# A ring of twelve supertiles, slot waits on the gather engine and indices loaded ahead in a graph network of six edge loops

## The chip, the cores and the metric

The kernel runs on one core of one Trainium2 chip. The metric is the device time of one execution in microseconds; the median of three runs before the change is 14382.22 us (14376.38 to 14383.3). The core has five engines: TensorE (PE, matmuls), VectorE (DVE), ScalarE (ACT), GpSimd (POOL, which issues the gathers here) and SyncE (SP, which issues the other transfers).

## The reference

A graph network of 12500 nodes with 32 features and 200000 edges that are sorted by their target `dst`. Four layers, each behind a layer norm and a relu, cut to what matters:

```python
# layer 0: three propagations
for _ in range(3):
    x = segment_sum(x[src], dst, N) / max(count, 1)
    final = final + x / 4
# layer 1: tensor product of x[src] with 9 edge numbers, summed over dst, mixed with W
# layer 2: attention over the edges of a target: softmax of q[dst].k[src], sum of v[src]
# layer 3: an edge MLP (32 -> 64 -> 256) gives weights of a product with x[src], summed over dst
```

Each layer gathers one row per edge by `src` and sums the edges' results by `dst`. So there are six loops over all edges: three propagations, the tensor product, attention and the edge convolution.

## The kernel before

The edges are cut into supertiles of 384 (three tiles of 128 edges, T = 3), four supertiles to a turn (U = 4), 131 turns (NI), 524 supertiles (S). The edges behind the last one are padding with a target that lies outside every window. As the edges are sorted, the targets of a supertile lie in a window of 64 nodes (W), and one sweep over the edges does.

For each supertile of a propagation: SP waits until the slot is free and loads the 384 indices (`load_idx`, L753 and L754); POOL waits for them and issues three gathers of 128 rows each from the node table in device memory (L844); ACT makes the three 128 x 64 one-hot matrices of the targets (L871 and L881); TensorE multiplies rows and one-hots into one 33 x 64 sum (L1028; the 33rd column of the rows is one and counts the edges); DVE adds the sum to the window of the accumulator (`add_window`, L386). Rows, one-hots and indices have a ring of U slots each. The slot is free when the matmul of the supertile four before is complete (the count `scattered`).

The last three loops have the same gather with other work behind it: DVE multiplies (L432) and TensorE sums (L1056) in the tensor product; attention forms products on DVE (L515) and messages (L559); the convolution runs the MLP on TensorE (L1167, L1175). There the slot is free when the product or the message that reads it is done (`prod_ready`, `msg_ready`), and SP loads further edge data for each supertile behind its indices.

What sets the order is the program of each engine, written out by hand, and counts that one engine raises and another waits for. Every engine has its own loop over the turns. In a loop's body the steps of neighbouring supertiles are skewed against each other (`back`).

Around each loop: SP stores the node table (L765, L769), DVE zeroes the accumulator (L359) and opens the windows (`open_windows`, L348 to L352, which counts `window_step`), and behind the loop TensorE turns the accumulator into rows (L1011). Before the change SP's index loads of a propagation begin right behind the table's store, whatever DVE is at.

```python
sp.wait_ge(p[slot_free], number(itg, u) + 1)                 # SP
sp.dma_start(idx[:, u, :], t["src"][...]).then_inc(p["idx_loaded"][u], 16)
pool.wait_ge(p["idx_loaded"][u], (w * NI + it + 1) * 16)     # POOL
```

Of the kernel before, what the change touches and what calls it, by code (L numbers as in the profile page):

```python
# [38 lines left out]
NI = -(-E // (ST * U))  # L39
S = NI * U  # L40
# [26 lines left out]
def back(here, before, u, skew):  # L67


    turn, slot = (here, u - skew) if u >= skew else (before, u - skew + U)  # L70
    return None if turn is None else (turn[0], turn[1], slot)


def sweeps(eng, n_sweeps, turn):


    with eng.Fori(0, n_sweeps) as w:
        turn((w * NI, 0), None)
        with eng.Fori(1, NI) as it:
            turn((w * NI + it, it), (w * NI + it - 1, it - 1))  # L80
        turn(None, (w * NI + NI - 1, NI - 1))


def number(itg, u):

    return itg * U + u


def build(nc, t):
    with ExitStack() as ctx:  # L90
# [22 lines left out]
        psum16 = psum[:, 3, 0:256].bitcast(BF16)  # L113
        kv_rows = peak[:, 0:NB * 2 * D].rearrange("p (b f) -> p b f", b=NB)
# [14 lines left out]
        idx = sb("idx", [P, U, T], I32)  # L129
# [82 lines left out]
        def sems(name, *more):  # L212
# [4 lines left out]
            for k in ("idx_loaded", "gathered") + tuple(m for m in more if m.endswith("_loaded")):  # L217
                p[k] = [sem(f"{name}_{k}{u}") for u in range(U)]
            return p
# [4 lines left out]
        prop = [sems(f"prop{k}", "agg_free") for k in range(3)]  # L224
# [43 lines left out]
        def _(dve):  # L268
# [58 lines left out]
            step(V.memset(rows[:, :, :, D:D + 1], 1.0))  # L327
# [33 lines left out]
            def windowed(p, turn):  # L361

                with dve.Fori(0, n_sweeps) as w:
                    open_windows(p, w)
                    turn((w * NI, 0), None)
                    with dve.Fori(1, NI) as it:
                        turn((w * NI + it, it), (w * NI + it - 1, it - 1))
                    turn(None, (w * NI + NI - 1, NI - 1))
                V.drain().then_inc(p["done"], 1)

            def window_column(it, u):
                return dve.value_load(off[0:1, bass.ds(it * U + u, 1)], min_val=0, max_val=NP)  # L372
# [7 lines left out]
            def add_window(p, k, source, credit, bank, itg, it, u):  # L380

                g = number(itg, u)
                window = acc[0:k, bass.ds(window_column(it, u), W)]
# [8 lines left out]
            for k in range(3):  # L392
# [6 lines left out]
                def turn(here, before):  # L399
                    for u in range(U):  # L400
                        if a := back(here, before, u, 1):
                            add_window(p, D + 1, "scattered", U, 0, *a)
                windowed(p, turn)
# [340 lines left out]
        def _(sp):  # L744
# [6 lines left out]
            def load_idx(p, slot_free, itg, it, u):  # L751

                sp.wait_ge(p[slot_free], number(itg, u) + 1)  # L753
                sp.dma_start(idx[:, u, :], t["src"][bass.ds(it * U + u, 1)].rearrange("a p t -> (a p) t")  # L754
                             ).then_inc(p["idx_loaded"][u], 16)

            def every_supertile(load):
                with sp.Fori(0, n_sweeps) as w:
                    with sp.Fori(0, NI) as it:
                        for u in range(U):  # L760
                            load(w * NI + it, it, u)

            for k in range(3):
                sp.wait_ge(node.sem, marks[f"prop{k}"])
                sp.dma_start(dram_nodes(tab[k]), flat(H)).then_inc(prop[k]["table_ready"], 16)  # L765
                every_supertile(lambda *a: load_idx(prop[k], "scattered", *a))
# [8 lines left out]
            every_supertile(tp_load)  # L775
# [8 lines left out]
            with sp.Fori(0, n_sweeps) as w:  # L784
                sp.wait_ge(at["window_step"], (w + 1) * WSTEPS)
                sp.nop(nofuse=True)
                with sp.Fori(0, NI) as it:
                    for u in range(U):
                        load_idx(at, "msg_ready", w * NI + it, it, u)
                        col = sp.value_load(off[0:1, bass.ds(it * U + u, 1)], min_val=0, max_val=NP)  # L790
                        for half, parts_of_q in ((slice(0, W), slice(0, 2 * D)), (slice(W, 2 * W), slice(2 * D, 3 * D))):
                            width = parts_of_q.stop - parts_of_q.start
                            sp.dma_start(qwin[half, u, 0:width], tab_q[bass.ds(col, W), parts_of_q]
                                         ).then_inc(at["qwin_loaded"][u], 16)
# [17 lines left out]
            def cv_load(itg, it, u):  # L812
                load_idx(cv, "msg_ready", itg, it, u)
# [4 lines left out]
            every_supertile(cv_load)  # L818
# [7 lines left out]
        def _(pool):  # L826
# [7 lines left out]
            for p, source, width in ((prop[0], tab[0], D), (prop[1], tab[1], D), (prop[2], tab[2], D),  # L834
                                     (tp, tab_tp, D), (at, tab_kv, 2 * D), (cv, tab_cv, D)):
# [15 lines left out]
        def _(act):  # L851
# [4 lines left out]
            def act_sweeps(p, turn):  # L856
                with act.Fori(0, n_sweeps) as w:
                    act.wait_ge(p["window_step"], (w + 1) * WSTEPS)
                    act.nop(nofuse=True)
                    turn((w * NI, 0), None)  # L860
                    with act.Fori(1, NI) as it:
                        turn((w * NI + it, it), (w * NI + it - 1, it - 1))
# [452 lines left out]
```

## Time and profile before

| | |
|---|---|
| timed runs, median of 3 | 14382.22 us |
| profiled execution, span | 16705.8 us (its own time beside it is not given) |
| granted TensorE clock | 1.000 |
| TensorE / VectorE / ScalarE / GpSimd busy | 9379.3 / 5506.3 / 6187.2 / 8989.0 us |
| gathers | 9432, of them 4716 in the propagations |
| index loads | 3144, 1.5 KB each |

The busy shares are means over six loops with different limits; a stage is read by itself. Times of rows are microseconds from the start of the span unless marked ns. What stands in brackets at the end of a row is the idle time of the engine before it and what ended it; "remote" there is a count raised by another engine that the trace can't name. TensorE's starts are recorded, its ends are modelled.

### The profile page before, as it was taken

Reading aid. Unit: us, or ns where it says so; the run is one execution under the profiler, and the core shown is the slowest. Engines: PE = TensorE matmul, PEld = TensorE weight load, DVE = VectorE, ACT = ScalarE, POOL = GpSimd, SP = SyncE. Lnnn points to the kernel's source line nnn. Section 1 sums busy time; section 2 is a strip of 40 time slices with the busy share of each in tenths; the row PEclk is TensorE's granted clock in tenths of the full one; section 3 lists DMA queues with packets and bytes.
Section 4 is the critical chain, followed back from the end, with each engine's and each line's share of the span. In section 5 each row is a group of like instructions: output and inputs, shape, how many; then the busy total and the mean of one; then the engine's idle time right before and its main releaser. Section 6 shows DMA issues by size and latency. Waiting matters only on the chain.

```text
span 16705.8 us, 245730 instructions
## 1 busy us (share of the span) xinstructions
PE 9379.3 (56%) x45784; PEld 6653.6 (40%) x45784; DVE 5506.3 (33%) x18632; ACT 6187.2 (37%) x19969; POOL 8989.0 (54%) x9439
## 2 busy tenths in 40 slices
PE   1111121111121111137777777888888879999999
PEld 1111121111121111126777676566666655555555
DVE  1000000000000000012222223555555558888886
ACT  2222222222222222222222222666666644444443
POOL 5666656666656666645555552444444435555553
DMA  1000000000000000001101011111111111111111
GB/s 20 11 11 11 11 10 15 11 11 11 11 13 11 11 11 11 11 13 13 13 13 13 13 13 22 18 18 18 18 18 18 18 22 20 19 20 20 19 20 17
DMA packets 1151607, 249.51 MB, mean 15 GB/s; under 512 B 982081, under 2 KB 1125005, under 8 KB 1150381
## 3 DMA queue, kind: packets, MB, share of 16 engines
q0 software_dynamic: 301824, 180.89, 7.1%
q1 hardware_dynamic: 849744, 68.15, 3.6%
q8 instruction: 20, 0.33, 0.0%
q14 instruction: 19, 0.15, 0.0%
HBM read 232.40 MB, written 15.67 MB: 15 GB/s over the span
## 4 chain that ended last, share of the span: by engine, by line
issue 27%; PE 27%; another core or an unknown queue 23%; DVE 8%; ACT 6%; DVEq 4%; POOL 2%; DMA 2%; SPq 1%; ACTq 1%; POOLq 0%
PE psum L1056 6%; PE psum L1123 5%; ACT dist L871 3%; DVE peak L686 3%; POOL rows L844 2%; PE psum L1141 2%; DVEq L372 2%; PE psum L1132 2%; PE psum L1097 2%; PE psum L1149 2%; PE psum L1011 1%; PE psum L1110 1%; PE psum L1113 1%; ACT onehot L881 1%
## 5 line engine op out<-in xcount | busy, mean ns | idle before, releaser
L844 POOL DMA_INDIRECT rows<-tab,idx x4716 | 4450.5, 944 | 2899.8 <-issue 1615.9
L1028 PE MATMUL psum<-onehot,rows 128*33 128x64 f32 x9432 | 1330.6, 312 | 5932.9 <-DMA rows<-tab,idx 3445.5
L1028 PEld LDWEIGHTS psum<-onehot,rows 128*33 128x33 f32 x9432 | 962.7, 167 | 6300.5 <-issue 4353.6
L881 ACT ACTIVATE onehot<-dist,one 128x192 f32<-128x192 f32 (+1 forms) x3144 | 1513.0, 481 | 5016.8 <-remote 3118.5
L386 DVE TENSOR_TENSOR acc<-acc,psum 33x64 f32 (+1 forms) x2620 | 555.1, 212 | 7660.7 <-remote 3991.6
L871 ACT ACTIVATE dist<-iota,rel 128x64 f32<-128x64 f32 x9432 | 2582.4, 338 | 486.5 <-DVE off L352 218.4
L844 POOL DMA_INDIRECT rows<-tab_kv,idx x1572 | 1484.5, 944 | 1927.0 <-DMA idx<-in_src 1581.7
L844 POOL DMA_INDIRECT rows<-tab_cv,idx x1572 | 1485.3, 945 | 1513.1 <-DMA idx<-in_src 1173.3
L844 POOL DMA_INDIRECT rows<-tab_tp,idx x1572 | 1564.6, 995 | 1223.4 <-DMA idx<-in_src 777.0
L1056 PE MATMUL psum<-onehot,peak 128*96 128x64 f32 x9432 | 1728.9, 368 | 461.1 <-issue 391.4
L1056 PEld LDWEIGHTS psum<-onehot,peak 128*96 128x96 f32 x9432 | 1587.6, 275 | 605.0 <-issue 541.4
L1175 PE MATMUL psum<-w,peak 65*128 65x256 f32 x3144 | 1534.7, 661 | 0.3 <-DVE msg L711 0.3
L1175 PEld LDWEIGHTS psum<-w,peak 65*128 65x128 f32 x3144 | 969.0, 328 | 807.7 <-issue 616.6
L695 DVE TENSOR_REDUCE onehot_t<-peak 128x144 f32<-128x1152 f32 x524 | 1164.0, 2221 | 0.0
L432 DVE TENSOR_TENSOR peak<-rows,sh 128x864 f32<-128x864 f32 x524 | 555.1, 1059 | 1583.2 <-remote 915.8
L494 DVE CUSTOM_DVE_ANT_0 psum<-psum,pen 128x384 f32<-128x384 f32 x1048 | 566.8, 583 | 952.1 <-PE psum L1149 811.4
L979 ACT ACTIVATE peak<-psum,b 64x384 f32<-64x384 f32 x524 | 301.4, 575 | 1548.2 <-PE psum L1167 1501.9
L914 ACT ACTIVATE pen<-psum 96x192 f32<-96x192 f32 x524 | 168.8, 322 | 1825.3 <-remote 1281.5
L1167 PE MATMUL psum<-peak,w 32*64 32x384 f32 x1048 | 805.5, 870 | 43.2 <-DMA peak<-in_feat 43.2
L1123 PE MATMUL psum<-mrep,onehot_t 128*128 128x4 f32 x3144 | 754.3, 357 | 104.9 <-issue 97.2
L1123 PEld LDWEIGHTS psum<-mrep,onehot_t 128*128 128x128 f32 x3144 | 708.9, 325 | 136.1 <-issue 116.0
L1149 PE MATMUL psum<-parts_t,pick 12*128 12x384 bf16 x1048 | 427.7, 509 | 253.7 <-ACT parts_t L958 243.5
(143 smaller groups left out, 11460.8 us busy)
## 6 DMA issues: line engine op xcount, KB each, us to landing
rows<-tab,idx POOLq DMA_INDIRECT x4716
idx<-in_src SPq DMA_DIRECT2D x3144, 1.5 KB
rows<-tab_tp,idx POOLq DMA_INDIRECT x1572
rows<-tab_kv,idx POOLq DMA_INDIRECT x1572
peak<-in_feat SPq DMA_DIRECT2D x524, 48.0 KB
rows<-tab_cv,idx POOLq DMA_INDIRECT x1572
sh<-in_sh SPq DMA_DIRECT2D x524, 13.5 KB
qwin<-tab_q SPq DMA_DIRECT2D x524, 8.0 KB
```

The lines of the kernel that those rows point to most:

```text
L386: V.tensor_tensor(window, window, psum[0:k, bank + u % 2, 0:W], ALU.add).then_inc(p["agg_free"], 1)
L494: ins = V.tensor_tensor_reduce(psum[:, 1 + k, 0:ST], psum[:, 1 + k, 0:ST], pen[:, u, :], 1.0, FLOOR, ALU.add, ALU.max, mloc[:, u % 2, k:k ...
L695: V.tensor_reduce(red[:, :, :], products.rearrange("p t (g i o) -> p (t g) o i", g=6, o=DH), AX, ALU.add).then_inc(cv["prod_step"], 1)
L844: pool.indirect_dma_start(rows[:, u, j, 0:width], None, source[:, :], bass.IndirectOffsetOnAxis(ap=idx[:, u, j:j + 1], axis=0)).then_inc(p ...
L871: ins = A.activation(dist[:, j * W:(j + 1) * W], iota[:, 0:W], ACT.Square, bias=rel[:, bass.ds(it * U + u, 1), j])
L881: A.activation(out, squares, ACT.Relu, bias=one[:, 0:1], scale=-1.0).then_inc(p["onehot_step"], 1)
L1028: ins = M.matmul(psum[0:D + 1, u % 2, 0:W], rows[:, u, j, 0:D + 1], onehot[:, u, j, 0:W], start=(j == 0), stop=(j == T - 1))
L1056: ins = M.matmul(psum[0:96, s % 2, c * W:(c + 1) * W], prod[:, s % 2, j, c * 96:(c + 1) * 96], onehot[:, s, j, 0:W], start=(j == 0), stop= ...
L1123: ins = M.matmul(psum[:, 6, j * HEADS:(j + 1) * HEADS], onehot_t[:, s, j * P:(j + 1) * P], mrep[:, s % 2, 0:D:DH], start=True, stop=True)
L1149: ins = M.matmul(psum[:, 1 + k, 0:ST], pick[:, k, :], parts_t[:, :], start=True, stop=True)
L1167: M.matmul(psum[0:MLP, 0, 0:ST], w1[:, :], feat[:, s, :], start=True, stop=True).then_inc(cv["hidden_ready"], 1)
L1175: ins = M.matmul(psum[:, 1 + 2 * (s % 2) + j // 2, j % 2 * 256:(j % 2 + 1) * 256], hidden[:, s % 2, j * P:(j + 1) * P], w2[:, :], start=Tr ...
```

## The change

Rows and one-hots of the propagations move into a part of the large buffer `peak` that is free then, with a ring of UP = 12 supertiles (`prop_rows`, `prop_onehot`). A turn of a propagation has twelve supertiles on every engine, and 44 turns (NIP). The number of supertiles is rounded up to a multiple of twelve, so all six loops have 528 supertiles; the other three keep turns of four, now 132.

SP no longer loads the indices of one supertile when its slot is free. It loads half a ring at once (six supertiles in a propagation, two in the other loops) as soon as the gathers that used that half have landed. In a propagation and in the other loops the first load waits for `window_step`. The wait for the free slot goes to POOL, ahead of each supertile's gathers; POOL waits for indices once per half.

The diff, cut to its core:

```diff
 U = 4
-NI = -(-E // (ST * U))
-S = NI * U
+UP = 12
+NIP = -(-E // (ST * UP))
+S = NIP * UP
+NI = S // U
+UH = U // 2
...
+        PROP0 = NB * D
+        prop_rows = peak[:, PROP0:PROP0 + UP * T * (D + 1)].rearrange("p (u t f) -> p u t f", u=UP, t=T)
+        PROP1 = PROP0 + UP * T * (D + 1)
+        prop_onehot = peak[:, PROP1:PROP1 + UP * T * W].rearrange("p (u t n) -> p u t n", u=UP, t=T)
...
-        idx = sb("idx", [P, U, T], I32)
+        idx = sb("idx", [P, UP, T], I32)
...
-            def load_idx(p, slot_free, itg, it, u):
-
-                sp.wait_ge(p[slot_free], number(itg, u) + 1)
-                sp.dma_start(idx[:, u, :], t["src"][bass.ds(it * U + u, 1)].rearrange("a p t -> (a p) t")
-                             ).then_inc(p["idx_loaded"][u], 16)
-
-            def every_supertile(load):
+            def load_idx(p, it, half, ring):
+                first, n = half * ring // 2, ring // 2
+                sp.dma_start(idx[:, first:first + n, :],
+                             t["src"][bass.ds(it * ring + first, n)].rearrange("a p t -> p a t")
+                             ).then_inc(p["idx_loaded"][half], 16)
+
+            def prop_indices(p):
                 with sp.Fori(0, n_sweeps) as w:
-                    with sp.Fori(0, NI) as it:
-                        for u in range(U):
-                            load(w * NI + it, it, u)
+                    sp.wait_ge(p["window_step"], (w + 1) * WSTEPS)
+                    sp.nop(nofuse=True)
+                    for half in range(2):
+                        load_idx(p, 0, half, UP)
+                    with sp.Fori(1, NIP) as it:
+                        for half in range(2):
+                            for pair in range(half * UP // 4, (half + 1) * UP // 4):
+                                sp.wait_ge(p["gathered"][pair], (w * NIP + it) * 32 * T)
+                            sp.nop(nofuse=True)
+                            load_idx(p, it, half, UP)
+
+            def every_supertile(p, load):
+                with sp.Fori(0, n_sweeps) as w:
+                    sp.wait_ge(p["window_step"], (w + 1) * WSTEPS)
+                    sp.nop(nofuse=True)
+                    for half in range(2):
+                        load_idx(p, 0, half, U)
+                        for u in range(half * UH, (half + 1) * UH):
+                            load(w * NI, 0, u)
+                    with sp.Fori(1, NI) as it:
+                        for half in range(2):
+                            for u in range(half * UH, (half + 1) * UH):
+                                sp.wait_ge(p["gathered"][u], (w * NI + it) * 16 * T)
+                            sp.nop(nofuse=True)
+                            load_idx(p, it, half, U)
+                            for u in range(half * UH, (half + 1) * UH):
+                                load(w * NI + it, it, u)
...
             def tp_load(itg, it, u):
-                load_idx(tp, "prod_ready", itg, it, u)
+                sp.wait_ge(tp["prod_ready"], number(itg, u) + 1)
...
+            for p, source in zip(prop, tab):
+                pool.wait_ge(p["table_ready"], 16)
+                with pool.Fori(0, n_sweeps) as w:
+                    with pool.Fori(0, NIP) as it:
+                        for u in range(UP):
+                            if u % (UP // 2) == 0:
+                                pool.wait_ge(p["idx_loaded"][2 * u // UP], (w * NIP + it + 1) * 16)
+                            pool.wait_ge(p["scattered"], number(w * NIP + it, u, UP) + 1)
+                            pool.nop(nofuse=True)
+                            for j in range(T):
+                                pool.indirect_dma_start(
+                                    prop_rows[:, u, j, 0:D], None, source[:, :],
+                                    bass.IndirectOffsetOnAxis(ap=idx[:, u, j:j + 1], axis=0)
+                                ).then_inc(p["gathered"][u // 2], 16)
...
-                            pool.wait_ge(p["idx_loaded"][u], (w * NI + it + 1) * 16)
+                            if u % UH == 0:
+                                pool.wait_ge(p["idx_loaded"][u // UH], (w * NI + it + 1) * 16)
+                            pool.wait_ge(p[slot_free], number(w * NI + it, u) + 1)
...
-                            g = number(a[0], a[2])
-                            pe.wait_ge(p["gathered"][u], (a[0] + 1) * 16 * T)
+                            g = number(a[0], a[2], UP)
+                            if u % 2 == 0:
+                                pe.wait_ge(p["gathered"][u // 2], (a[0] + 1) * 32 * T)
...
-                                ins = M.matmul(psum[0:D + 1, u % 2, 0:W], rows[:, u, j, 0:D + 1],
-                                               onehot[:, u, j, 0:W], start=(j == 0), stop=(j == T - 1))
+                                ins = M.matmul(psum[0:D + 1, u % 2, 0:W], prop_rows[:, u, j, :],
+                                               prop_onehot[:, u, j, :], start=(j == 0), stop=(j == T - 1))
```

What is left out here gives the same loops on ACT, DVE and TensorE a ring of twelve (`ring=UP`, `n=NIP`), and the attention and convolution loads the wait that `tp_load` shows.

## Rows read from the trace of the kernel before

**Rows 1.** Busy time by stage; us of the stretch, busy (instructions), clock, DMA share, GB/s.
```profile
core 0: us, PE busy (x) PEld busy (x) DVE busy (x) ACT busy (x) POOL busy (x), PEclk, DMA share, GB/s
58.00:2452.00 2394.00, 441.81 (x3132) 319.62 (x3132) 121.19 (x525) 670.72 (x2096) 1483.49 (x1572) 1.00 0.09 11
2518.00:4910.00 2392.00, 442.45 (x3138) 320.29 (x3138) 121.89 (x526) 670.80 (x2096) 1483.69 (x1572) 1.00 0.09 11
4974.00:7371.00 2397.00, 442.68 (x3138) 320.31 (x3138) 121.58 (x527) 670.52 (x2096) 1483.28 (x1572) 1.00 0.09 11
7468.00:10159.00 2691.00, 2106.02 (x12490) 1894.38 (x12490) 638.73 (x1040) 785.44 (x2603) 1564.45 (x1572) 1.00 0.10 13
10354.00:13570.00 3216.00, 2783.17 (x14605) 1945.97 (x14606) 1834.73 (x9900) 2036.81 (x6265) 1484.19 (x1572) 1.00 0.12 18
13718.00:16569.00 2851.00, 2698.45 (x7300) 1430.13 (x7300) 2387.87 (x5737) 1304.85 (x4707) 1484.99 (x1572) 1.00 0.15 20
```

**Rows 2.** The same view of the five stretches between the stages, their sum.
```profile
sum 570.00, PE 340.42 PEld 316.52 DVE 222.16 ACT 29.50 POOL 0.78; mean PE 68.08 PEld 63.30 DVE 44.43 ACT 5.90 POOL 0.16
```

**Rows 3.** Costliest groups, the propagations' gathers: busy, mean of one, idle before, releasers.
```profile
L844 POOL DMA_INDIRECT rows<-tab,idx x4716 | 4450.5, 944 | 2899.8 <-issue 1615.9 <-DMA idx<-in_src 1283.9
```

**Rows 4.** Timeline, POOL: first and last of 21 gathers; start, length, idle before.
```profile
2044.81 0.94 POOL L844 DMA_INDIRECT rows<-tab,idx  x1 [5.48 <-DMA idx<-in_src]
...
2069.76 0.94 POOL L844 DMA_INDIRECT rows<-tab,idx  x1 [0.31 <-issue]
```

**Rows 5.** Timeline of a propagation around a wait of POOL's.
```profile
1996.84 0.84 PE L1028 MATMUL psum<-onehot,rows 128*33 128x64 f32 x6 [2.99 <-DMA rows<-tab,idx]
...
2010.21 23.29 SPq L754 DMA_DIRECT2D idx<-in_src  x7
2010.25 0.21 DVE L386 TENSOR_TENSOR acc<-acc,psum 33x64 f32 x1 [11.70 <-remote]
...
2012.55 0.94 POOL L844 DMA_INDIRECT rows<-tab,idx  x1 [6.15 <-DMA idx<-in_src]
```

**Rows 6.** Waits, 200 to 2300 us: total us, times, longest.
```profile
DVE acc L386 <- remote: 1080.3, 108, 13.8
```

**Rows 7.** Timeline of TensorE in the tensor product.
```profile
8513.94 3.14 PE L1056 MATMUL psum<-onehot,peak 128*96 128x64 f32 x18 [0.87 <-ACT pen L914]
...
8517.78 3.14 PE L1056 MATMUL psum<-onehot,peak 128*96 128x64 f32 x18
...
8528.89 0.26 PE L1056 MATMUL psum<-onehot,peak 128*96 128x64 f32 x1 [0.32 <-issue]
8529.61 0.41 PE L1056 MATMUL psum<-onehot,peak 128*96 128x64 f32 x1 [0.45 <-issue]
```

**Rows 8.** Timeline of attention, POOL's and DVE's rows.
```profile
11609.59 0.95 POOL L844 DMA_INDIRECT rows<-tab_kv,idx  x1 [0.30 <-issue]
...
11612.98 0.25 DVE L515 TENSOR_TENSOR qk<-psum,rows 128x96 f32<-128x96 f32 x1
...
11618.69 0.25 DVE L515 TENSOR_TENSOR qk<-psum,rows 128x96 f32<-128x96 f32 x1
```

**Rows 9.** Timeline, start of the second propagation.
```profile
2515.06 10.56 DVE L359 MEMSET acc<- 33x12608 f32 x1 [2.57 <-issue]
2518.32 0.94 POOL L844 DMA_INDIRECT rows<-tab,idx  x1 [66.30 <-DMA idx<-in_src]
...
2528.09 0.43 DVE L352 TENSOR_SCALAR off<-start 128x524 int32<-128x524 f32 x1
```

**Rows 10.** DMA issues: count, KB each, median us to landing.
```profile
tab<-H SPq DMA_DIRECT2D x3, 1568.0 KB, 5.2
```

**Rows 11.** Timeline, start of the tensor product.
```profile
7467.74 0.42 DVE L352 TENSOR_SCALAR off<-start 128x524 int32<-128x524 f32 x1
7467.88 1.10 POOL L844 DMA_INDIRECT rows<-tab_tp,idx  x1 [97.06 <-DMA idx<-in_src]
```

More of the change, by code:

```diff
@@ L64, in inc, with back, sweeps, number @@
         self.n += 1
-def back(here, before, u, skew):
-    turn, slot = (here, u - skew) if u >= skew else (before, u - skew + U)
+def back(here, before, u, skew, ring=U):
+    turn, slot = (here, u - skew) if u >= skew else (before, u - skew + ring)
     return None if turn is None else (turn[0], turn[1], slot)
-def sweeps(eng, n_sweeps, turn):
+def sweeps(eng, n_sweeps, turn, n=NI):
     with eng.Fori(0, n_sweeps) as w:
[L78 to L86, printed above, removed]
+        turn((w * n, 0), None)
+        with eng.Fori(1, n) as it:
+            turn((w * n + it, it), (w * n + it - 1, it - 1))
+        turn(None, (w * n + n - 1, n - 1))
+def number(itg, u, ring=U):
+    return itg * ring + u
 def build(nc, t):
@@ L210, in build, with sems @@
         marks = {}
-        def sems(name, *more):
+        def sems(name, *more, slots=U):
             p = {k: sem(f"{name}_{k}") for k in
@@ L216, in sems @@
                  if not k.endswith("_loaded")}
-            for k in ("idx_loaded", "gathered") + tuple(m for m in more if m.endswith("_loaded")):
-                p[k] = [sem(f"{name}_{k}{u}") for u in range(U)]
+            p["idx_loaded"] = [sem(f"{name}_idx_loaded{h}") for h in range(2)]
+            for k in ("gathered",) + tuple(m for m in more if m.endswith("_loaded")):
+                p[k] = [sem(f"{name}_{k}{u}") for u in range(slots)]
             return p
-        prop = [sems(f"prop{k}", "agg_free") for k in range(3)]
+        prop = [sems(f"prop{k}", "agg_free", slots=UP // 2) for k in range(3)]
         tp = sems("tp", "agg_free", "sh_loaded", "prod_ready", "fold_copied", "folded")
@@ L326, in _ @@
             step(V.tensor_copy(ident16[:, :], ident[:, :]))
-            step(V.memset(rows[:, :, :, D:D + 1], 1.0))
+            step(V.memset(prop_rows[:, :, :, D:D + 1], 1.0))
             def bnf(x):
@@ L399, in turn @@
                 def turn(here, before):
-                    for u in range(U):
-                        if a := back(here, before, u, 1):
-                            add_window(p, D + 1, "scattered", U, 0, *a)
-                windowed(p, turn)
+                    for u in range(UP):
+                        if a := back(here, before, u, 1, UP):
+                            add_window(p, D + 1, "scattered", UP, 0, *a, ring=UP)
+                windowed(p, turn, NIP)
                 dve.wait_ge(p["table_ready"], 16)
@@ L894, in prop_turn @@
                 def prop_turn(here, before):
-                    for u in range(U):
-                        if a := back(here, before, u, 0):
-                            make_onehot(prop[k], *a)
-                act_sweeps(prop[k], prop_turn)
+                    for u in range(UP):
+                        if a := back(here, before, u, 0, UP):
+                            make_onehot(prop[k], *a, ring=UP)
+                act_sweeps(prop[k], prop_turn, NIP)
             deviation(1)
@@ L1017, in _ @@
                 p = prop[k]
[L1018 removed]
+                pe.sem_inc(p["scattered"], UP)
                 def turn(here, before):
[L1021 to L1024 removed]
+                    for u in range(UP):
+                        if a := back(here, before, u, 0, UP):
+                            g = number(a[0], a[2], UP)
+                            if u % 2 == 0:
+                                pe.wait_ge(p["gathered"][u // 2], (a[0] + 1) * 32 * T)
                             pe.wait_ge(p["onehot_step"], 2 * g + 3)
```

77 lines of the change are left out of this document (37 added, 40 removed).

## The prediction

> **What bounds the kernel now.** I read the stages first, because the page's shares average over six loops with different limits. The busy time by stage [rows 1] gives three propagations of 2394, 2392 and 2397 us, the tensor product 2691, attention 3216 and the edge convolution 2851, each of 524 supertiles; between them lie 570 us [rows 2], before the first gather 58, and after the last one 16705.8 - 16569 = 137. In a propagation no engine is near full: POOL is busy for 1483 of 2394 us.
>
> Next the gather line [rows 3]: 4716 gathers, 944 ns each, 1283.9 us of idle time ended by the transfer of the indices. That is the wait the change removes. What a gather costs when nothing holds it is read from a stretch without such a wait [rows 4]: 21 gathers start from 2044.81 to 2069.76, so 24.95 / 20 = 1.2475 us each, 3.743 a supertile. All 4716 at that pace are 5883 us; the propagations take 7183, so 1300 us are waits.
>
> Then I ask what the indices wait for [rows 5]. The matmul at 1996.84 lasts 0.84 us by the record, but DVE's add, which needs it, comes at 2010.25 after 11.70 us of idle time, and SP's index load, which waits for the same count, at 2010.21: both 12.5 us late. POOL has then used up its ring of four (4 x 3.743 = 15.0 us) and stands for 6.15. The waits name no engine here ("remote"): in 2100 us of one propagation, 108 of DVE's waits are of this kind, 1080.3 us [rows 6]. So the 1284 us come from late completions of TensorE's, not from the 2.34 us of an index load (2010.21 to 2012.55, [rows 5]): a slot's own round, an index load of 2.34, three gathers of 3.74, as long again as the load for the rows to land (an estimate from it) and the matmul's 0.84, is 9.3 us and fits into 15.0.
>
> **Are those late completions there when nothing is recorded?** All turns on this. The recorded span is 16705.8 us, the timed median 14382.2: 2324 us apart, and no other time of the recorded execution is given. If the late completions belong to the recording, the timed kernel runs at the stages' undisturbed pace. Propagations: 5883. Tensor product: TensorE's steady step is 8517.78 - 8513.94 = 3.84 us [rows 7], x 524 = 2012, against 2691 recorded; the next slow supertile shows single matmul records 0.72 us apart (8528.89, 8529.61), an engine that crawls although its operands are there. Convolution: 2851, TensorE busy for 2698 of it. Outside the stages: 58 + 570 + 137 = 765. The sum is 11511, which leaves 2871 us for attention, 5.48 per supertile. Its recorded mean is 3216 / 524 = 6.14, and the step from one product to the next is 5.71 in [rows 8]. It fits, with nothing left over for late completions in the propagations. The other reading, that everything is slower by 14% when recorded, would put the convolution at 2851 x 0.861 = 2455 us with 2388 us of DVE work in it [rows 1], 97% busy in a chain of dependent steps; I hold that unlikely.
>
> Two places of the Trainium skill bear on it, on opposite sides. "Runtime: NRT & Kernel Launch", section "The ~15µs preamble/postamble breakdown", says that the profile's total and the execution time differ by a fixed gap of about 6.2 us; by that rule the late completions would be the kernel's own and the change would be worth its full 1284 us (the first rival below). This case differs by 2324 us, so the measurement does not agree. "NOTIFIC — the notification-queue block", section "Overflow: three behaviours, one of which stalls the engine", says that the block's internal pipeline holds its producer back rather than lose a record, so recording can throttle an engine; that is the forecast's case. No run here shows that block's counters.
>
> **The change part by part**, against the timed pace.
> *The wait on the slot and the indices loaded ahead, propagations.* Undisturbed, POOL is already never idle between gathers, so the indices loaded ahead give nothing: 0. If the late completions are real they give up to 1284 us, with nothing late next, as POOL has twelve slots (12 x 3.743 = 45 us) against a hold of 12.5. POOL's waits per supertile stay one (the slot instead of the indices) and one more per six; the gap between two gathers is 0.30 us across a supertile's border as within it [rows 4], so I take 0. I found no row with a wait for a slot in that place; 0.1 us each would be 158 us.
> *Twelve per turn.* 524 supertiles become 528, all padding, run in full by every stage. Propagations: 4 x 3.743 x 3 = 45 us. Tensor product 4 x 3.84 = 15. Attention 4 x 5.48 = 22. Convolution 4 x 2851 / 524 = 22. Sum 104. Nothing hides them, as the limiting engine does them.
> *The first indices.* Now SP loads them beside the table's store, and POOL's first gather is at 2518.32 while DVE still zeroes the accumulator; the windows are open at 2528.09 + 0.43 = 2528.52 [rows 9]. The changed SP waits for the windows before its first load, so the first gather comes at 2528.6 plus a landing. The landing is 2.34 us by the nearest row [rows 5], a load of 128 rows; the new one has six times as many pieces. The upper bound is the 5.2 us of a 1568 KB store [rows 10]. I take 2.34, the same kind of load: 2531.0, 12.7 us later, to 15.5 at most. POOL sets the pace, so its start moves the whole stage: 3 x 12.7 = 38, to 47. Tensor product: first gather 7467.88, windows 7467.74 + 0.42 = 7468.16 [rows 11], so 7470.6, 2.7 later; the convolution has the same order of lines, 2.7 more. Attention waits for the windows already: 0. Sum 43.
> *SP's order in the last three stages.* What SP loads for a supertile now stands behind a wait for two gathers of the turn before, which have landed long since where TensorE sets the pace: 0. In attention the gathers start 2.3 us sooner, but end at 11610.54 while the product that reads them runs at 11618.69 [rows 8]: already 8 us of slack less the landing, so 0.
> *Ring and one-hots elsewhere in memory.* Same shapes of matmul, ACT and DVE work; 0 by the same rows, and TensorE, busy for 442 of 2394 us, would cover a slower read.
>
> Sum: 104 + 43 = 147 us, 14382 + 147 = **14530**.
>
> **The rivals.**
> *The waits are real (faster).* Same costs, but the 1284 us go: 14382 + 147 - 1284 = 13245. For it: the page names exactly this wait, and the stages' undisturbed sum leaves attention's pace as a free term. Against it: the 2324 us, and the fixed rhythm of the crawl. It decides from completions over 15.0 - 9.3 = 5.7 us late in unrecorded runs. Chance 0.12. Half of them real gives 14382 + 147 - 642 = 13890; chance 0.08.
> *It cancels.* Some 150 us of waits survive unrecorded, and the price eats them: 14380. Chance 0.09.
> *The halves come late (slower still).* In the last three stages an index half can be reloaded only when two gathers of that half have landed, and POOL has two supertiles, 7.5 us, until it needs it. The rows' landing and the load need 2.34 + 2.34 = 4.7 to 2.34 + 5.2 = 7.5. In the tensor product POOL's work, 3 x (995 + 303) ns = 3.89 us a supertile (the mean of 995 is 1564.45 / 1572 in [rows 1]), is as long as TensorE's, so 1 us lost per half, 264 times, is 264 us: 14530 + 264 = 14790. Against it: the margin. Chance 0.05.
>
> **How the numbers follow.** The forecast has 0.66, with a range of its own of 14440 to 14640: below it the new landing and padding at a faster unrecorded pace, above it the 158 us of slot waits at two thirds. What a measurement of this kernel can tell from no change is about 0.2%, 29 us. Faster 0.12 + 0.08 = 0.20, same 0.09, slower 0.66 + 0.05 = 0.71. The range of 14200 to 14800 takes in the late halves and leaves out the two faster cases, 0.20.
>
> **What would show it.** Right: the changed kernel's recorded span falls by some 1150 us (to about 15550), POOL's waits for indices in the propagations gone and each about 1990 us long, first gathers some 13 us later behind the table's store, while the timed median rises. That is the sign that the waits were the recording's. Wrong: a timed median that falls along with the span; gathers further apart than 1.2475 us in a stretch without waits; or POOL in the tensor product waiting for halves.

## The result and the profile after

The changed kernel takes 14674.04 us (median of 4 runs, 14645.83 to 14693.43) against 14380.47 of the kernel before on the same chip: ratio 1.0203, 95% interval 1.0188 to 1.0217, or 294 us slower. The forecast was 14530, slower, with a range of 14200 to 14800. The recorded span is 14670.6 us and that execution's own time 14672.74; before, the recorded span lay 2324 us above the timed median. The measured rise is twice the forecast's 147 us, and 14674 lies outside the forecast's own range of 14440 to 14640.

Busy time by stage of the changed kernel, first gather to last, which answers to [rows 1] (us of the stretch, busy (instructions) of PE, PEld, DVE, ACT, POOL, clock, DMA share, GB/s):

```profile
58.00:2050.00 1992.00, 388.93 (x3144) 328.08 (x3144) 121.19 (x528) 675.51 (x2112) 1496.99 (x1584) 1.00 0.12 13
2134.00:4114.00 1980.00, 388.93 (x3144) 328.11 (x3144) 111.99 (x524) 673.35 (x2105) 1496.71 (x1584) 1.00 0.12 14
4197.00:6177.00 1980.00, 388.95 (x3144) 328.14 (x3144) 112.02 (x524) 673.61 (x2106) 1496.58 (x1584) 1.00 0.12 14
6285.00:8453.00 2168.00, 2038.46 (x12609) 1873.58 (x12610) 642.64 (x1049) 811.80 (x2627) 1680.39 (x1584) 1.00 0.14 16
8643.00:11545.00 2902.00, 2787.75 (x14714) 1958.05 (x14715) 1861.78 (x9975) 2076.00 (x6314) 1495.98 (x1584) 1.00 0.13 20
11696.00:14532.00 2836.00, 2716.95 (x7354) 1440.94 (x7354) 2393.94 (x5775) 1315.64 (x4743) 1498.94 (x1584) 1.00 0.15 20
```

Read against [rows 1] this looks like a gain: each propagation is about 415 us shorter, the tensor product 523, attention 314. But the timed kernel became slower, so [rows 1] can't show the pace of the timed executions. The gather groups of the changed kernel, which answer to [rows 3] (busy, mean ns | idle before, and what ended it):

```profile
L875 POOL DMA_INDIRECT peak<-tab,idx x4752 | 4490.3, 945 | 1666.3 <-issue 1447.1 <-DMA idx<-in_src 219.2
L892 POOL DMA_INDIRECT rows<-tab_tp,idx x1584 | 1680.4, 1061 | 595.5 <-issue 458.9 <-DMA idx<-in_src 133.2 <-DVE peak L440 3.5
```

In the propagations POOL is idle for its own issue, 0.30 us a gather; the 219.2 us for indices are nearly all waits ahead of the three loops (the 84.36 us below is one of them). The pace of [rows 4] stands: the timeline near the end of the first propagation has five gathers 4.99 / 4 = 1.2475 us apart.

```profile
2044.01 0.94 POOL L875 DMA_INDIRECT peak<-tab,idx  x1 [0.30 <-issue]
...
2049.00 0.95 POOL L875 DMA_INDIRECT peak<-tab,idx  x1 [0.30 <-issue]
2050.50 1.25 PEld L1078 LDWEIGHTS psum<-peak 128*33 128x33 f32 x12 [8.69 <-issue]
2050.50 1.49 PE L1078 MATMUL psum<-peak 128*33 128x64 f32 x12 [8.46 <-DMA peak<-tab,idx]
...
2059.95 1.49 PE L1078 MATMUL psum<-peak 128*33 128x64 f32 x12 [7.96 <-DMA peak<-tab,idx]
```

The same rows show something new: the last matmuls of the loop start 10.0 us after the last gather has ended (2049.95). The start of the second propagation, which answers to [rows 9]:

```profile
2114.91 0.35 SPq L797 DMA_DIRECT2D tab<-H  x1
...
2117.92 10.56 DVE L367 MEMSET acc<- 33x12608 f32 x1 [2.57 <-issue]
...
2130.97 0.43 DVE L360 TENSOR_SCALAR off<-start 128x528 int32<-128x528 f32 x1
2131.47 0.97 SPq L761 DMA_DIRECT2D idx<-in_src  x2
...
2134.31 0.94 POOL L875 DMA_INDIRECT peak<-tab,idx  x1 [84.36 <-DMA idx<-in_src]
```

The first gather comes 2134.31 - 2114.91 = 19.4 us behind the table's store; before it was 6.3, in a later recording of that kernel (the run e8_before below):

```profile
2080.92 0.33 SPq L765 DMA_DIRECT2D tab<-H  x1
...
2087.20 0.94 POOL L844 DMA_INDIRECT rows<-tab,idx  x1 [66.73 <-DMA idx<-in_src]
```

And in the tensor product the gathers mean 1061 ns rather than 945. The timeline shows why, POOL's and DVE's rows:

```profile
7015.61 0.94 POOL L892 DMA_INDIRECT rows<-tab_tp,idx  x1 [0.30 <-issue]
7016.78 1.06 DVE L440 TENSOR_TENSOR peak<-rows,sh 128x864 f32<-128x864 f32 x1 [2.43 <-DMA rows<-tab_tp,idx]
7016.86 1.79 POOL L892 DMA_INDIRECT rows<-tab_tp,idx  x1 [0.30 <-issue]
```

A gather that starts 0.08 us after DVE's multiply takes 1.79 us instead of 0.94; it ends at 7018.65, 0.81 us after the multiply (7017.84).

### The profile page after: what moved, and what is told of

Its sections match the earlier page's. It is cut to its first block, busy times and chain, and to the rows that moved or that the text cites. A ratio compares the mean times of both kernels' runs of the same rounds, so it can differ in the third digit from the quotient of the medians.

```text
span 14670.6 us, 241851 instructions
## 1 busy us (share of the span) xinstructions
PE 9178.4 (63%) x46120; PEld 6682.1 (46%) x46120; DVE 5546.4 (38%) x18772; ACT 6277.5 (43%) x20121; POOL 9169.7 (63%) x9511
## 4 chain that ended last, share of the span: by engine, by line
POOL 39%; issue 27%; PE 15%; DVE 12%; DVEq 4%; DMA 1%; ACT 1%; POOLq 1%; SPq 0%; ACTq 0%
POOL peak L875 30%; POOL rows L892 10%; PE psum L1173 4%; DVE peak L694 3%; PE psum L1191 2%; PE psum L1199 2%; PE psum L1060 2%; DVE psum L502 1%; PE psum L1147 1%; DVEq L380 1%; PE psum L1182 1%; DVEq L384 1%; DVE peak L675 1%; PE psum L1160 1%; DVE peak L689 1%
## 5 line engine op out<-in xcount | busy, mean ns | idle before, releaser
L875 POOL DMA_INDIRECT peak<-tab,idx x4752 | 4490.3, 945 | 1666.3 <-issue 1447.1
L1078 PE MATMUL psum<-peak 128*33 128x64 f32 x9504 | 1175.7, 312 | 4900.5 <-DMA peak<-tab,idx 4894.5
L1078 PEld LDWEIGHTS psum<-peak 128*33 128x33 f32 x9504 | 991.8, 173 | 5084.0 <-issue 5084.0
L930 ACT ACTIVATE peak<-dist,one 128x192 f32<-128x192 f32 x1584 | 720.0, 455 | 3573.4 <-PE psum L1078 3479.2
L892 POOL DMA_INDIRECT rows<-tab_tp,idx x1584 | 1680.4, 1061 | 595.5 <-issue 458.9
L1106 PE MATMUL psum<-onehot,peak 128*96 128x64 f32 x9504 | 1659.1, 370 | 178.3 <-DVE peak L440 177.7
L930 ACT ACTIVATE onehot<-dist,one 128x192 f32<-128x192 f32 (+1 forms) x1584 | 804.5, 508 | 139.3
## 6 DMA issues: line engine op xcount, KB each, us to landing
sh<-in_sh SPq DMA_DIRECT2D x528, 13.5 KB, 1.7
```

What stands on the lines that cost most here:

```text
L875: pool.indirect_dma_start(prop_rows[:, u, j, 0:D], None, source[:, :], bass.IndirectOffsetOnAxis(ap=idx[:, u, j:j + 1], axis=0)).then_inc( ...
L892: pool.indirect_dma_start(rows[:, u, j, 0:width], None, source[:, :], bass.IndirectOffsetOnAxis(ap=idx[:, u, j:j + 1], axis=0)).then_inc(p ...
L930: A.activation(out, squares, ACT.Relu, bias=one[:, 0:1], scale=-1.0).then_inc(p["onehot_step"], 1)
L1078: ins = M.matmul(psum[0:D + 1, u % 2, 0:W], prop_rows[:, u, j, :], prop_onehot[:, u, j, :], start=(j == 0), stop=(j == T - 1))
L1106: ins = M.matmul(psum[0:96, s % 2, c * W:(c + 1) * W], prod[:, s % 2, j, c * 96:(c + 1) * 96], onehot[:, s, j, 0:W], start=(j == 0), stop= ...
```

## The experiments

The runs came in five sets, each on one chip, with the kernel before run beside the others. The kernel before stood at 14380 us in three sets and at 14558 and 14566 in two others, one chip showing both levels, and all its executions in a set stayed at that set's level. So what follows compares ratios and spans within one set, and says where it can't.

**Both kernels again.** Unchanged, in two further sets.

> The kernel before once more, unchanged, for a second recorded execution. If the late completions of TensorE's belonged to that one recording, this one has none or fewer: propagations of about 1961 us (1572 gathers at 1.2475) instead of 2394, and a span that stands by the timed median, 14380 to 14560. Rival, the kernel itself is held: the span is again near 16700.

Measured: 14578.89 us, ratio 1.0008 (0.9999 to 1.0016), span 14562.1. Its gathers, and its waits from 200 to 2000 us (total us, times, longest):

```profile
L844 POOL DMA_INDIRECT rows<-tab,idx x4716 | 4452.1, 944 | 1606.1 <-issue 1539.3 <-DMA idx<-in_src 66.7
L844 POOL DMA_INDIRECT rows<-tab_tp,idx x1572 | 1719.8, 1094 | 578.6 <-issue 478.7 <-DMA idx<-in_src 99.8
```

```profile
DVE acc L386 <- PE psum L1028: 1694.8, 480, 3.8
```

The 1283.9 us of [rows 3] are 66.7, and DVE waits at most 3.8 us for a sum, released by the matmul itself; the waits of [rows 6], up to 13.8 us with no engine named, are gone. The propagations take 1963 us instead of 2394, while the convolution, 2848 us, is as long as in [rows 1].

> The changed kernel once more, unchanged, on the chip of this call beside its parts. The tensor product took 2167 us in its first recording and 2327 in the run with the last three loops' part, which has the same tensor product. If the gathers' meeting with the multiply depends on when the rows land, it is again some length between 2100 and 2350, and the ratio to the kernel before between 1.015 and 1.025. Rival: the ring of twelve ahead of it shortens it, 2167 again.

Measured: 14817.51 us, ratio 1.017 (1.0157 to 1.0183), span 14797.1, a tensor product of 2301.4 us.

> The kernel before, unchanged, recorded once more. Its median was 14380 us in two sets of runs and 14558 to 14566 in two others; in the one clean recording, with a span of 14562.1, the tensor product takes 2198.5 us and 422 of its 1572 gathers are held by DVE's multiply. Theory (the 180 us between the two levels are held gathers): where the median is 14380, no gather of the tensor product is held, its gathers mean 944 ns, and the stage takes about 2015 us; where it is 14560, 2198 again. Rival (the levels differ by the chip's own speed in every loop): at 14380 all six loops are 1.2% shorter and the gathers' mean in the tensor product stays at 1094 ns.

Measured: 14380.33 us, span 14382.8, tensor product 2017.0 us. All other stages agree with the recording at 14562.1 to within 3 us; the tensor product's 181.5 us are the whole difference of 179.3. The theory holds, but not as I had put it: 488 gathers are still a little long here, and in the other recording 284 last longer than 1.0 us, not the 422 that I had called held. POOL and DVE, steady state of this run:

```profile
7204.01 0.95 POOL L844 DMA_INDIRECT rows<-tab_tp,idx  x1 [0.30 <-issue]
7205.26 1.04 POOL L844 DMA_INDIRECT rows<-tab_tp,idx  x1 [0.31 <-issue]
7206.61 0.94 POOL L844 DMA_INDIRECT rows<-tab_tp,idx  x1 [0.30 <-issue]
...
7204.43 1.06 DVE L432 TENSOR_TENSOR peak<-rows,sh 128x864 f32<-128x864 f32 x1 [2.67 <-PE psum L1056]
...
7208.28 1.06 DVE L432 TENSOR_TENSOR peak<-rows,sh 128x864 f32<-128x864 f32 x1 [2.58 <-PE psum L1056]
```

and of the recording with a span of 14562.1:

```profile
7202.27 0.95 POOL L844 DMA_INDIRECT rows<-tab_tp,idx  x1 [0.31 <-issue]
7203.52 1.77 POOL L844 DMA_INDIRECT rows<-tab_tp,idx  x1 [0.30 <-issue]
7205.59 0.94 POOL L844 DMA_INDIRECT rows<-tab_tp,idx  x1 [0.30 <-issue]
...
7203.41 1.06 DVE L432 TENSOR_TENSOR peak<-rows,sh 128x864 f32<-128x864 f32 x1 [3.36 <-PE psum L1056]
...
7208.01 1.06 DVE L432 TENSOR_TENSOR peak<-rows,sh 128x864 f32<-128x864 f32 x1 [3.40 <-DMA rows<-tab_tp,idx]
```

One kernel, two rhythms. In the first (the good one from here on) the gather starts 0.83 us behind the multiply's start and is held for 0.10; POOL's step is 3 x 1.25 + 0.10 = 3.85 us, TensorE's own, and 483 of 1572 gathers stand at 0.8 to 0.9 us. In the second (the bad one) 424 gathers start 0.0 to 0.2 us behind it, and DVE waits for the rows. Whether such a gather is held turns on hundredths of a microsecond: the 142 that start up to 0.044 us behind the multiply's start are not held, and the 282 that start 0.045 us or more behind it all are, by up to 0.89 us. So the bad rhythm has no steady step: POOL's is 3.74 us without a held gather and 4.5 to 4.6 with one, mixed to a mean of 4.20. The view of the waits over the tensor product says which rhythm a run is in: who releases DVE's multiply, in the first run

```profile
DVE peak L432 <- PE psum L1056: 1257.1, 476, 2.7
DVE peak L432 <- DMA rows<-tab_tp,idx: 79.5, 31, 4.0
```

and in the second

```profile
DVE peak L432 <- DMA rows<-tab_tp,idx: 1434.6, 484, 3.6
DVE peak L432 <- PE psum L1056: 54.1, 16, 3.5
```

> The changed kernel, unchanged, beside it. Theory: it falls into held gathers wherever it runs (2167 us and 219 long gathers in one recording, 2301 and 387 in the other), since the indices loaded ahead let POOL run on until it meets DVE's multiply: 14670 to 14820, ratio 1.020 where the kernel before stands at 14380 and 1.017 where it stands at 14560. Rival (what is held depends on the chip alone): no held gathers where the kernel before has none, a tensor product of some 2030 us and 14540, ratio 1.011.

Measured: 14656.98 us, ratio 1.0194 (1.0177 to 1.0211), span 14652.5, tensor product 2155.7 us with 208 gathers over 1.0 us. The kernel before, in the same set, was in the good rhythm; the changed one was not in any of its three recordings (219, 387 and 208 long gathers).

**The padding alone.** The kernel before with 528 supertiles:

```diff
-NI = -(-E // (ST * U))
+NI = 3 * -(-E // (ST * U * 3))
```

> The kernel before with 528 supertiles instead of 524, nothing else. My sum of the prediction: four more supertiles at each stage's own pace are 104 us, so 14380 + 104 = 14485. Rival A, the surplus of 147 us over the forecast is padding that costs more than other supertiles: 14380 + 104 + 147 = 14630. Rival B, the 1284 us of waits for indices were real and only the new parts are dear: the recorded span and the timed median of this one stay 2300 us apart; if it is the recording, another kernel of the same loops may or may not be caught by it.

Measured: 14707.83 us, ratio 1.0102 (1.0086 to 1.0118), 150 us and not 104; the span is 14701.0, so this kernel's recording is undisturbed too. The tensor product takes 2236.5 us with 307 held gathers, in a set in which the kernel before was at its slow level (14558). The propagations take 1982 to 1986 us, some 20 more than in e8_before rather than 15: for the last 36 gathers of the first one POOL needs 53.1 us instead of 44.9. It waits there for indices, which SP loads when a slot is free, and the rows in those slots land up to 10.7 us after their issue (2.3 in mid-loop).

**The last three loops alone.** The kernel with 528 supertiles, and in its last three loops the halves and the slot wait on POOL:

```diff
-                load_idx(tp, "prod_ready", itg, it, u)
+                sp.wait_ge(tp["prod_ready"], number(itg, u) + 1)
...
-                            pool.wait_ge(p["idx_loaded"][u], (w * NI + it + 1) * 16)
+                            if slot_free is None:
+                                pool.wait_ge(p["idx_loaded"][u], (w * NI + it + 1) * 16)
+                            else:
+                                if u % UH == 0:
+                                    pool.wait_ge(p["half_loaded"][u // UH], (w * NI + it + 1) * 16)
+                                pool.wait_ge(p[slot_free], number(w * NI + it, u) + 1)
```

> The padding, and in the tensor product, attention and convolution alone the indices loaded ahead and the slot wait on POOL; the propagations as before. Theory 1: in the tensor product a gather that starts under DVE's multiply is held until it ends, and with the indices ahead POOL runs into that more often; then this costs some 110 us over the padding alone: 14485 + 110 = 14595. Rival: the last three loops don't care for where the indices come from; then it equals the padding alone, 14485.

Measured: 14812.04 us, ratio 1.0172 (1.0158 to 1.0186): 104 us more than the padding alone in the same set. The two recorded spans are 118 us apart, of which the tensor product has 91 (2327.3 us, 414 long gathers) and attention 12.

**The propagations alone.** The changed kernel with the last three loops' indices loaded one supertile at a time as before, so padding and ring of twelve:

```diff
-                sp.wait_ge(tp["prod_ready"], number(itg, u) + 1)
+                load_one(tp, "prod_ready", itg, it, u)
...
-                            if u % UH == 0:
-                                pool.wait_ge(p["idx_loaded"][u // UH], (w * NI + it + 1) * 16)
-                            pool.wait_ge(p[slot_free], number(w * NI + it, u) + 1)
+                            pool.wait_ge(p["one_loaded"][u], (w * NI + it + 1) * 16)
```

> The padding and the propagations' part alone (ring of twelve, indices ahead); tensor product, attention and convolution load indices as before. From the traces, the propagations cost 54 us of length (45 of it padding) and the gaps behind them 12.6 + 37.8 us: theory 1 expects 14380 + 104 + 60 = 14545 and the missing 110 us in the other part. Rival: the ring of twelve itself is what is dear: 14674 as the whole change.

Measured: 14703.38 us, ratio 1.0099 (1.0085 to 1.0113), the same as the padding alone. Three late starts cost 53 us (13.4, 21.0 and 18.3 between last and first gather), propagations shorter by 6.4 us each give 19 back, and the convolution is 28 shorter (2842.4 against 2870.5), which I can't explain. The 19 us are moved rather than won: with twelve slots POOL no longer stands at a propagation's end (44.9 us for its last 36 gathers), but the gaps behind the three propagations are 21.0, 18.3 and 5.9 us longer, 19 us more than the late start of 13.1 in each of the first two.

**The first indices early.** The changed kernel, in a propagation:

```diff
-                    sp.wait_ge(p["window_step"], (w + 1) * WSTEPS)
-                    sp.nop(nofuse=True)
                     for half in range(2):
+                        sp.wait_ge(p["scattered"], number(w * NIP, (half + 1) * UP // 2 - 1, UP) + 1)
+                        sp.nop(nofuse=True)
                         load_idx(p, 0, half, UP)
```

> The changed kernel, with the first two index loads of each propagation waiting for the ring's slots (free at once) instead of the windows. By the price of the first gathers, 12.6 us at the head and 13.1 us behind each later table store, it gains 12.6 + 2 x 13.1 = 39 us over the changed kernel. Rival: DVE's window opening is the end that comes last, as the one-hots wait for it too; then 0.

Measured: 14778.49 us, ratio 1.0144 (1.0129 to 1.0159), 39 us less than the changed kernel in that set. Ahead of the three propagations 12.4, 12.8 and 12.3 us are gone; the two recorded spans differ by 19 only, as 11.5 us in the tensor product and 6 in the propagations stand against it in that one execution.

**One operand of the multiply in PSUM.** ACT copies the nine edge numbers of a supertile to PSUM (one copy more per supertile), and DVE's multiply reads them there; in the changed kernel and in the kernel before:

```diff
+                        A.activation(psum[:, 4 + a[2], 0:T * SHK],
+                                     sh[:, a[2], :, :].rearrange("p t j -> p (t j)"),
+                                     ACT.Copy).then_inc(tp["sh_copied"], 1)
...
                                 rows[:, u, :, 0:D].unsqueeze(2).to_broadcast([P, T, SHK, D]),
-                                sh[:, u, :, :].unsqueeze(3).to_broadcast([P, T, SHK, D]),
+                                psum[:, 4 + u, 0:T * SHK].rearrange("p (t j) -> p t j", t=T)
+                                .unsqueeze(3).to_broadcast([P, T, SHK, D]),
```

> The changed kernel, with ACT copying the nine edge numbers of a supertile to PSUM in the tensor product, so that DVE's multiply reads one operand from SBUF instead of two. Theory 1 (the two-input multiply holds POOL's gathers): no gather lasts longer than 0.96 us, the tensor product falls from 2167 us to TensorE's pace, 528 x 3.85 = 2033, and the time to 14674 - 134 = 14540. Rival: the gathers are long for another reason (DMA traffic, indices): lengths of gathers and time stay, 14674, or get worse by ACT's 528 copies.

Measured: 14536.08 us, ratio 0.9983 (0.9974 to 0.9992). The tensor product takes 2029.1 us:

```profile
L893 POOL DMA_INDIRECT rows<-tab_tp,idx x1584 | 1494.0, 943 | 644.0 <-issue 502.4 <-DMA idx<-in_src 119.9 <-DVE peak L440 21.7
```

Of the 119.9 us for indices, 108.9 are the gap ahead of the loop. 468 gathers start under a multiply, at all distances from 0 to 1.05 us behind its start, and none is longer than 1.0 us. One of them, 0.32 us behind, DVE's and POOL's rows:

```profile
7008.09 1.05 DVE L440 TENSOR_TENSOR peak<-rows,psum 128x864 f32<-128x864 f32 x1 [2.81 <-ACT psum L960]
...
7008.41 0.94 POOL L893 DMA_INDIRECT rows<-tab_tp,idx  x1 [0.30 <-issue]
```

> The kernel before with 524 supertiles, rings of four and indices per supertile, and only the edge numbers of the tensor product copied to PSUM by ACT. If the held gathers set the tensor product's pace in the kernel before as well (2236 us for 528 in the run with padding alone), it falls to 524 x 3.85 = 2017 and the time by about 200 us, a ratio of 0.986 to the kernel before, below every kernel so far. Rival: with a load of indices between, POOL had slack there, and the gain is under 50 us.

Measured: 14385.54 us, ratio 0.9873 (0.9859 to 0.9888), tensor product 2011.5 us, 1 gather over 1.0 us. That is faster than both kernels in that set, and level with the kernel before (14380) where that one is in its good rhythm.

**The padding's indices spread.** In both of these, the padding's gathers read different rows instead of row 0:

```diff
-        a = _np.concatenate([a, _np.full((EP - E, a.shape[1]), fill, a.dtype)])
+        pad = _np.full((EP - E, a.shape[1]), fill, a.dtype)
+        if name == "src":
+            pad[:, 0] = _np.arange(1, 4 * (EP - E), 4) % N
+        a = _np.concatenate([a, pad])
```

> The changed kernel with the edge numbers in PSUM (14536 us against 14558 of the kernel before, ratio 0.9983, gap of 84.7 us between two propagations), and the padding's indices spread over 2752 different places instead of all being row 0; no edge reads less or more. Theory (gathers that all read one row land late): a gather of the loop's end then lands 2.4 us after its issue as in mid-loop, not 8.2, the last matmul starts some 8 us sooner behind the last gather (10.3 us after its end with one row), each gap between propagations falls from 84.7 to about 77, the three of them are worth 24 us and the ends of the last three loops up to 15 more: ratio about 0.996. Rival (the loop's end is late because TensorE waits for pairs, or because POOL's last descriptors are slow to be worked off whatever they read): gaps stay at 84.7 and the ratio at 0.998.

Measured: 14505.1 us. The ratio missed, 1.0086 (1.0073 to 1.01), because the kernel before was at its fast level this time (14379.63); the span is 33.7 us below that without the spreading, recorded in another set, and the two gaps between propagations are 76.0 and 75.5 us instead of 84.7 and 84.3. DMA issues at the end of the first propagation, 2030 to 2062 us (count, median us to landing), here

```profile
peak<-tab,idx POOLq DMA_INDIRECT x15, 2.3
```

and in the changed kernel, in mid-loop (1000 to 1100) and at that end:

```profile
peak<-tab,idx POOLq DMA_INDIRECT x81, 2.4
...
peak<-tab,idx POOLq DMA_INDIRECT x16, 8.2
```

> The kernel before with the edge numbers in PSUM (14385.5 us, ratio 0.9873) and the padding's indices (1216 of them, 3.2 supertiles, all row 0) spread over different rows. Theory: the last matmul of a propagation, 7.3 us after the start of the last gather with one row, comes 4 to 5 us sooner, in three propagations 13 us, and up to 12 more at the other loops' ends: about 14365, ratio 0.986. Rival: nothing, 0.9873.

Measured: 14365.05 us, ratio 0.9988 (0.9979 to 0.9997), 20 us below the kernel it was made from, which ran in another set; the three gaps behind propagations are 4.8, 4.0 and 4.3 us shorter. It is the fastest of all, and it lies 15 us below the kernel before even at that one's fast level: no execution of it took over 14367.67 us, none of the kernel before in that set under 14375.91.

The two pairs also show what the change costs when no gather is held. With one operand in PSUM and the padding spread, in one set, the two kernels are 14505.1 - 14365.05 = 140 us apart; without the spreading, from two sets, 14536.08 - 14385.54 = 151. The forecast of the change was 147.

## Why the prediction was right, and where its sizes were wrong

The direction and the reason for it were right: the wait that the profile named was not in the timed kernel. The size was half of what was measured, and that 14674 lies within 14200 to 14800 is in part luck: the upper end was set by the late halves, which did not come.

The last set has both kernels side by side, both recordings clean: spans 14382.8 and 14652.5, 269.7 us apart. Stages run from the first gather's start to the last one's end; us:

| part | before | after | difference | forecast |
|---|---|---|---|---|
| three propagations | 5894.3 | 5930.6 | +36 | 45 (padding) |
| ahead of the first | 57.5 | 71.0 | +13.5 | 12.7 |
| two gaps between them | 132.2 | 168.8 | +36.6 | 25.4 |
| gap to the tensor product | 99.5 | 108.6 | +9.1 | 2.7 |
| tensor product | 2017.0 | 2155.7 | +138.7 | 15 |
| attention, with the gap ahead | 3052.9 | 3092.6 | +39.7 | 22 |
| convolution, with the gap ahead | 2992.3 | 2986.0 | -6.3 | 24.7 |
| tail | 137.1 | 139.2 | +2 | 0 |

*What the late completions were.* Right, and shown by two unchanged recordings whose span equals the timed median to within 0.12%: the 1283.9 us of [rows 3] were that one recorded execution's, and the wait that the page named was worth nothing. Whether the recording held that execution or it was slow by itself stays open, as its own time is not on record; in all later recordings the span lies 1.8 to 2.2 us below that execution's own time. I had expected part of the hold to stay in the new span (15550); all of it went. The forecast by which the tensor product, undisturbed, takes 2012 us measured 2017.0, the propagations' 5883 measured 5894.3, and the 2871 that were left for attention 2861.8.

*The wait moved to POOL.* Zero in the propagations, as forecast: they are 12 us longer for 15 us of padding each, and the gathers keep their 1.2475 us.

*The first indices.* The mechanism was right, with 13.1 us for 12.7, and the experiment that loads them early takes back 37.5 ahead of the three loops. The gaps between propagations grew by 18.3 each all the same, since I had considered the loop's start only. At its end 7.2 supertiles of padding, 3.2 before, all gather row 0 and land late; spreading those rows takes back 8.7 us a gap in the changed kernel and 4.4 in the kernel before, so 4.3 of the 5.2 us that each gap grew beyond the first gather's delay.

*SP's order in the last three stages: 0.* This is the term that failed. In the last set the forecast lacks 122 us, and the tensor product alone is 124 us over its 15. What the other stages are over and under cancels (attention 18 over, the gaps behind the propagations 18, the convolution 31 under and the propagations 9), so that the rest of the sum came out well is partly luck. Where the kernel before was in the bad rhythm as well, the tensor product still grew by 103 us (2198.5 to 2301.4, of which 15 to 17 are the padding's supertiles), and the step alone, over the padding alone, cost 104 us in one set. The term held TensorE's 3.84 us as the tensor product's pace and asked only whether a wait would come late. I had worked out POOL's step there as 3.89 us, as long as TensorE's, and used it for the rival of the late halves alone; the 995 ns mean of [rows 1] against 944 elsewhere was a sign of gathers being held that I passed over. The rival was not it either: POOL waits for indices for 137.8 us in the last recording, 108.6 of them ahead of the loop:

```profile
L892 POOL DMA_INDIRECT rows<-tab_tp,idx x1584 | 1667.6, 1053 | 596.7 <-issue 458.9 <-DMA idx<-in_src 137.8
```

With one operand of the multiply in PSUM the same order of SP's costs the tensor product nothing: 2029.1 / 528 = 3.843 us a supertile, and 2011.5 / 524 = 3.839 without it.

The Trainium skill has this lock: "SBUF — State Buffer", section "Who interferes with whom", says that a VectorE instruction with both inputs in SBUF contends with a GpSimd instruction that reads SBUF, and that one with at most one SBUF input, outside its 2-port modes, does not. The traces agree on both: beside the two-input multiply the 282 gathers that are held mean 1.78 us in the recording at 14562.1, and 468 beside the one-input form stay at 0.94.

What stays open: why the changed order always ended in the bad rhythm. That SP's index load no longer paces POOL there, so that POOL runs on until it meets the multiply, is argued, not shown. The padding alone was in the bad rhythm too (2236.5 us), but so was the kernel before in that set; what the padding does in a set where that one stands at 14380 was not run, and neither was what decides a set's level. Nor do I know why attention is 0.03 us a supertile slower with halves (2902.4 / 528 against 2886.2 / 528 with the padding alone), or why the convolution is shorter in every kernel with the ring of twelve.

## What to carry to other kernels

Hold the recorded span against the timed median before pricing any wait; where they lie far apart (here 16%), the waits may be that recording's, and a second recording settles it. Where two engines have nearly the same step, small shifts can decide which rhythm they keep, and a gain elsewhere can be lost there: read the mean duration of the instruction itself, not the idle time alone, and take the conflict away (here one operand in PSUM) rather than moving the order. Padding is work, and padding that reads one and the same row was slow work here, at the place where a loop drains.

## What the runs showed of the hardware

- One recorded execution showed completions of TensorE's 12.5 us late in its propagations, and all loops but the convolution 12 to 33% longer than later (16705.8 us of span against a timed median of 14382.2); the next recordings of the same program show none of it (14562.1 and 14382.8).
- A gather of POOL's that is held by a two-input DVE multiply of 1.06 us ends 0.81 to 0.83 us after the multiply, in all ten recordings with that multiply; the price is up to 0.89 us, less the later the gather starts, and 0.10 at 0.83 us behind the multiply's start. Gathers that start up to 0.04 us behind the multiply's start are not held at all, in any of the ten.
- One program had two rhythms in its tensor product, a steady 3.85 us a supertile and a mixture of 3.74 and 4.5 to 4.6 with a mean of 4.20, 180 us apart in 14400. The times of all executions of a set stood at one of the two levels.
- Gathers of 128 times the same row landed 8.2 to 8.8 us after their issue (medians of 15 or 16 at a loop's end, in four recordings with the ring of twelve), against 2.3 to 2.4 for gathers of different rows.
